# Six on-chip copies of a decoder layer's key stack issued from GpSimd's queue in place of SyncE's

**Profiler page.** The page is one execution under the profiler, slowest core; times in us unless marked ns, Lnnn a source line. Parts: engine busy times, 40 slices in busy tenths (PEclk is TensorE's granted clock), DMA queues, the critical chain, the costliest instruction groups (busy, mean ns, idle before and its releaser), DMA issues.

```text
span 149.6 us, 3832 instructions
## 1 busy us (share of the span) xinstructions
PE 143.1 (96%) x1427; PEld 123.6 (83%) x1427; DVE 101.0 (67%) x257; ACT 80.4 (54%) x182; POOL 74.2 (50%) x111
## 2 busy tenths in 40 slices
PE   6999999989998999999999999999999999999893
PEld 2468989978896988988876988898879979989792
DVE  0469996875685886967852876567687478649721
ACT  0587898665554575455634424444348976259200
POOL 3307463899000008889999988995940133100000
PEclk9999999999999999999999999999999999999999
DMA  3999846677999997733333100000032100031022
GB/s 113 354 293 350 305 129 180 177 181 202 242 211 307 309 243 182 269 130 133 130 134 130 59 0 7 0 0 0 25 96 67 31 2 0 4 103 35 0 70 70
DMA packets 11882, 19.73 MB, mean 132 GB/s; under 512 B 1972, under 2 KB 8820, under 8 KB 11608
## 3 DMA queue, kind: packets, MB, share of 16 engines
q1 hardware_dynamic: 11128, 18.53, 41.6%
q10 hardware_dynamic: 704, 0.90, 2.1%
q0 software_dynamic: 32, 0.07, 0.1%
HBM read 12.15 MB, written 0.92 MB: 87 GB/s over the span
## 4 chain that ended last, share of the span: by engine, by line
PE 70%; SPq 12%; DMA 5%; DVE 4%; ACT 3%; issue 3%; POOL 1%; ACTq 0%; POOLq 0%
PE bank L1107 12%; SPq L323 12%; PE bank L1091 11%; PE bank L1375 7%; PE bank L1332 6%; PE bank L1183 5%; DMA k_st<-part_s 5%; PE bank L1142 5%; PE bank L1393 4%; PE bank L1386 4%; PE bank L1221 3%; PE bank L1210 3%; PE bank L1229 2%; PE bank L1321 2%; PE bank L1199 2%
## 5 line engine op out<-in xcount | busy, mean ns | idle before, releaser
L573 ACT ACTIVATE pt_s<-bank 112x448 f32<-112x448 f32 x32 | 16.5, 543 | 13.2 <-PE bank L1210 13.1
L870 DVE TENSOR_REDUCE nmax<-bank 112x4 f32<-112x448 f32 x32 | 18.4, 615 | 1.4 <-PE bank L1199 1.4
L708 DVE BATCH_NORM_STATS2 stats<-x_s 112x6 f32<-112x256 f32 x24 | 9.6, 422 | 6.2 <-DMA x_s<-x 5.6
L1183 PE MATMUL bank<-k_st,q_st 96*112 96x112 bf16 x128 | 11.9, 215 | 1.1 <-DMA k_st<-part_s 0.7
L370 POOL TENSOR_SCALAR low_s<-w_s,thr 128x512 f32<-128x512 f32 x8 | 12.6, 1578 | 0.2 <-POOL thr L438 0.2
L371 POOL TENSOR_SCALAR w_s<-w_s,thr 128x512 f32<-128x512 f32 x8 | 12.5, 1568 | 0.0
L1332 PE MATMUL bank<-p2t_s,ctx_r 125*128 125x112 f32 x96 | 12.0, 275 | 0.0
L1183 PE MATMUL bank<-q_st,k_st 96*112 96x112 bf16 x128 | 11.9, 215 | 0.0
L1210 PE MATMUL bank<-ms_s,sel_s 128*112 128x112 bf16 x128 | 11.8, 214 | 0.0
L409 POOL TENSOR_TENSOR part_s<-rest_s,part_s 128x448 bf16<-128x448 f32 x8 | 8.3, 1042 | 6.9 <-ACT part_s L480 6.9
L646 ACT ACTIVATE h_s<-bank,b_s 128x448 f32<-128x448 f32 x16 | 10.2, 639 | 2.7 <-PE bank L1375 2.6
(11 more groups left out here) (142 smaller groups left out, 376.0 us busy)
## 6 DMA issues: line engine op xcount, KB each, us to landing
ctx_t<-ctx_cols SPq DMA_DIRECT2D x4, 750.0 KB, 17.5
ctx_r<-ctx_rows SPq DMA_DIRECT2D x4, 750.0 KB
w_s<-w_t SPq DMA_DIRECT2D x2, 1024.0 KB, 9.8
q_st<-part_s SPq DMA_DIRECT2D x12, 112.0 KB, 2.5
k_st<-part_s SPq DMA_DIRECT2D x12, 112.0 KB, 2.3
q_st<-part_s SPq DMA_DIRECT2D x6, 224.0 KB, 4.2
k_st<-part_s SPq DMA_DIRECT2D x6, 224.0 KB, 5.8
x_s<-x SPq DMA_DIRECT2D x2, 448.0 KB, 6.5
```

Source lines behind the costliest of these rows:

```text
L573: act.activation(pt_s[:, g, :, :], banks[2 + g % 2][0:S, 0:GH * S].rearrange("p (h s) -> p h s", h=GH), ACT.Exp, scale=DH ** -0.5).then_in ...
L870: dve.tensor_reduce(nmax[:, b % 2, GH * g:GH * g + GH], banks[score_bank(b, g)][0:S, 0:GH * S].rearrange("p (h s) -> p h s", h=GH), AX.X, ...
L1183: pe.matmul(banks[bank][0:S, S * i:S * i + S], of_head(left, b, GH * g + i), of_head(right, b, GH * g + i), start=(i == 0), stop=False)
```

**Timings so far.**

| what | value |
|---|---|
| median of 3 runs | 151.34 us (151.28 to 151.59) |
| the profiled execution | 151.44 us |
| span of its profile | 149.6 us |
| busy: TensorE / VectorE / ScalarE / GpSimd | 96% / 67% / 54% / 50% |
| granted TensorE clock | full in all 40 slices |
| DMA queue of SyncE (q1) | 18.53 MB, 41.6% of 16 engines' span |
| GpSimd's own queue (q0) | 32 packets, 0.07 MB |

**Task.**

```python
# x (8,112,256), ctx (8,375,256); 16 heads of 16; sparse mask j%32==0 or |i-j|<=64
x = x + attn(layernorm(x))             # qkv, scores, masked softmax, values, w_out, biases
x = x + xattn(layernorm(x), ctx, ctx)  # Wq, Wk, Wv, softmax over 375
x = x + ffn(layernorm(x))              # 256 -> 1024 gelu -> 256, ternary weights

# in attn:
qkv = x @ w_qkv + b_qkv
scores = einsum('bhid,bhjd->bhij', q, k) * dh ** -0.5
```

**Modification.** The six key copies of unit 1 leave SyncE's list. GpSimd issues the same six, on its own queue, after its eighth third part and before its next work. They count on a semaphore of their own, and whoever waited for unit 1 (TensorE before batch 2, SyncE before the context loads, GpSimd before the first ternary weight) now waits for both. Data, sizes and destinations are the same.

```diff
+        def wait_stacks(eng, unit):
+            if unit == 1:
+                eng.wait_ge(qk_ld[unit], 16 * COPIES)
+                eng.wait_ge(qk_pool, 16 * COPIES)
+            else:
+                eng.wait_ge(qk_ld[unit], 32 * COPIES)
...
             for unit in range(len(UNITS)):
                 for side, j in ((0, 0), (0, 1), (1, 0), (0, 2), (1, 1), (1, 2)):
-                    stack(unit, side, j)
+                    if (unit, side) != (1, 1):
+                        stack(unit, side, j)
             ffn_weights(1)
...
-            for of in qk_ld:
-                sp.wait_ge(of, 32 * COPIES)
+            for unit in range(len(UNITS)):
+                wait_stacks(sp, unit)
...
             for n in range(4, 8):
                 third_part(n)
+            for c in range(COPIES):
+                pool.wait_ge((p1_ok, p2_ok, p3_ok)[K_PARTS[c]], 4)
+                pool.dma_start(k_st0[c:QK:COPIES, 1].rearrange("p h t -> p (h t)"),
+                               part0_s[:, 1, K_PARTS[c], 1].rearrange("p k t -> p (k t)")).then_inc(qk_pool, 16)
             pool.wait_ge(xnp_ok, 2 * KD)
...
-            for of in qk_ld:
-                pool.wait_ge(of, 32 * COPIES)
+            for unit in range(len(UNITS)):
+                wait_stacks(pool, unit)
...
                 if b in (0, 2, HB):
-                    pe.wait_ge(qk_ld[b // 2], 32 * COPIES)
+                    wait_stacks(pe, b // 2)
```

More of the change, by code:

```diff
@@ L216, in build @@
             "xnp_ok xnt_ok qkp_ok p1_ok r1_ok p2_ok p3_ok vp_ok v_ok xb_ok")
-        qk_ld = sems("qk_ld0 qk_ld1 qk_ld2")
+        qk_ld, qk_pool = sems("qk_ld0 qk_ld1 qk_ld2"), sem("qk_pool")
         wa_p, wa_ok, ws_ok, wsp_ok, thr_sum, thr_mean, thr_ok, low_ok, tern_ok = sems(
```

**After the run.** The kernel now needs 3.6% more time.

The changed kernel takes 157.03 us (156.19 to 158.42, 4 runs) against 151.47 us (151.28 to 152.05, 4 runs) of the kernel before: a ratio of 1.0365, 95% interval 1.0315 to 1.0415. It is 5.6 us slower, where 1.3 us were forecast. The traced execution took 157.65 us, with a span of 155.8 us against 149.6. Medians in this document are over all runs of a kernel and ratios over its fast runs alone, since some executions fall in a slower state.

The account below looks back on a forecast made before the run. TensorE was taken to set the pace, running almost without a gap from batch 0 on. A 2.0 us wait before batch 2 less 0.7 us gained before batch 4 gave +1.3 us: 152.6 us, 8 times in 10 between 150.6 and 154.6.

Parts of the forecast that it names:

- The issue cost: On GpSimd, after its last third part ends at 29.37 us: six issues at about 1 us each, ending at 35.4 us.
- The prediction's way to the other side: Before batch 2: issues of 0.76 us, last landing at 35.5 us, only the gain left, 150.7 us; chance of faster 0.20.
- The landing: GpSimd's six copies beside unit 2's: 2.5 us or somewhat more, in at 37.8 us; TensorE stands 2.0 us before batch 2.
- What follows the stall: TensorE's work behind the 2.0 us wait before batch 2: all of it moves along, nothing further added.
- The gain of 0.7 us before batch 4: SyncE rid of six issues, unit 2 lands 3.8 us earlier; only TensorE's 0.68 us wait before batch 4 is saved.
- GpSimd's later work: Shifts by some 6 us; low part of output weight ends near 42.2 instead of 36.2 us; nothing added to the time.
- The sum: Whole kernel: +2.0 us wait before batch 2, less 0.7 us gain before batch 4, is +1.3 us; slower 0.73.

**Why the prediction had the direction and not the size.**

**The main cause.** The change lets SyncE put the copies of unit 2 (twelve of 224 KB, for batches 4 to 7) into flight 3.4 us earlier (28.8 us in place of 32.2), just when GpSimd issues the six of 112 KB that TensorE needs next, for batch 2. The 16 DMA engines are then full (a share of 0.96 at 32 to 34 us and 1.08 at 34 to 36, before 0.75 and 0.56), and the six take 3.6 to 7.9 us to land. With unit 2's copies held back, and nothing else changed, the same six copies on the same queue landed in 2.2 to 2.6 us and batch 2 started without a wait. With the six issued by ScalarE's hardware queue instead, beside the same large copies, they landed in 3.7 to 6.8 us, so it is not GpSimd's queue that is slow. In the changed kernel batch 2 started at 40.12 us and not at 35.82. With a stall of about that length (4.24 us idle) put in before batch 2, and all queues left alone, the kernel before took 157.67 us, beside 157.03 us of the changed kernel: the stall and what follows it are the whole loss. The Trainium skill, "DMA: Bandwidth & Descriptors", section "Issuing engines are not separate DMA queues", says that transfers of all issuing engines run on the same 16 DMA engines and interleave, so that a second issuer saves only issue time; these runs agree: the six moved copies landed late in GpSimd's queue and in ScalarE's.

**The issue cost, said to be about 1 us each.** It was 0.53 us each, 3.21 us for all six. This step erred on the dear side and is not the reason for the loss: the last issue began at 32.14 us, and with the 2.5 us to landing that it had when unit 2 was held back it would have been in by 34.7 us, ahead of batch 2. The prediction's way to the other side, issues of 0.76 us each, a landing of 2.3 us and then a gain of 0.7 us, had its first condition met, and more; it failed on the landing.

**The landing, said to be 2.5 us or somewhat more.** This step failed. The prediction saw that the copies would run beside larger ones, and yet took almost the landing time of SyncE's small copies with no second queue beside them (2.3 us, at a DMA share of 0.68 from 24 to 32 us). The trace before already hinted at the price of full engines: unit 2's own key copies, twice as large, landed in 5.8 us in the median, with the share at 0.91 to 1.15 from 38 to 50 us. The last of the six took 7.9 us and landed at about 40.05 us and not at 37.8, which makes the stall 4.3 us and not 2.0. The Trainium skill's fit for the software queue (same page, section "Anatomy of one DMA — SWDGE (gpsimd) path") is 2.0 us plus the bytes over 436 GB/s, for 112 KB an estimate of 2.3 us; the 2.2 to 2.6 us of the uncrowded copies agree, the 3.6 to 7.9 us of the crowded ones are up to three times that.

**What follows the stall, said to move along and no more.** This step failed too: it put the clock at nothing, without a reason. After the 4.03 us of idleness TensorE was granted 0.50 of its clock, the 1.2 GHz level, for some 6 us, and batch 2's scores took 7.69 us in place of 4.89: 2.8 us. With the standing time filled by matmuls that do nothing useful, the clock stayed full in every run and the scores took 4.92 us. The medians fell by only 1.0 us in both kernels in which a stall was filled this way (157.03 to 156.04 for the changed kernel, 157.67 to 156.65 for the one with a stall alone), and by time alone neither pair is clearly apart. In their traces 1.23 and 0.55 us went in a gap at batch 5 that has no wait in the program. On the other side, with unit 2 held back the one run at full clock took 153.0 us and the three at a mean clock of 0.978 to 0.989 took 156.26 to 156.93. So 2.8 us is what the half clock costs where it acts, and filling the stall gave back 1 to 2 us of it; where the rest went is only partly shown. The Trainium skill, "TensorE: Matmul & The Clock Gate", section "The HAM clock gate", has the throttled state as the default that activity releases. The traces of the idle and of the filled stall agree (0.50 and 1.00 of the clock behind them); the run of 153.0 us at full clock shows that a gap does not cost it every time.

**The gain of 0.7 us before batch 4, from unit 2 landing 3.8 us earlier.** The number came, the reason did not; that is luck. The wait is gone, and from batch 2's transpose to batch 4's start the changed kernel takes 54.33 - 47.81 = 6.52 us against 48.06 - 40.71 = 7.35, so 0.8 us. But unit 2's last copy, issued 1.6 us earlier, took 9.5 us and not 7.3, and was in at 48.6 us, before at 48.0. The wait went because TensorE reached batch 4 some 7 us later. With a stall put into the kernel before and no queue touched, it was gone as well.

**GpSimd's later work, said to cost nothing.** Right: the low part of the output weight was done at 39.5 us, 3.3 us later than before and not 6, and the first output projection came at 47.8 us.

**The sum.** Forecast was 2.0 - 0.7 = 1.3 us. The trace has 4.3 + 2.8 - 0.8 = 6.3 us; over all runs it is 5.6 us. Of the 5 us that the trace has more, 2.8 us are the clock and 2.3 us the longer stall. In the latter two errors partly cancel: the issues ended 2.8 us earlier than forecast (32.6 in place of 35.4 us), the last landing came 5 us later behind them (7.4 in place of 2.4 us).

**What to carry to other kernels.**

A second issuing engine buys issue time and no transfer capacity. Before moving transfers to it, look at what the freed queue will start sooner: if it is less urgent, it will run beside the urgent ones, so price their landing from rows where the DMA engines are full. The load can be added up first: here SyncE alone, with a copy of 112 KB every 0.64 us, kept the engines 0.68 busy; a second queue with one every 0.53 us would ask, by an estimate from these numbers, for some 0.8 more, 1.5 in all. And where TensorE is dense, count behind a stall of several microseconds a stretch at half clock as well, likely though not certain; in the trace here that was 4.3 us plus 2.8 us.

**What the runs showed that was not expected.**

- A GpSimd DMA issue of 112 KB took 0.53 us, less than SyncE's 0.60 us for the same copy; the single one in the trace before took 0.76 us.
- Single issues can be much longer than their neighbours: SyncE's copies, 0.60 us each as a rule, took up to 1.67 us in the changed kernel, ScalarE's 0.64 to 1.13 us. Full DMA engines alone do not explain it: the longest, 2.06 us, is in the kernel before at 33.4 us, with the DMA share at 0.75 and then 0.56. What makes it was not tried.
- Pulling the six copies forward to 22.4 us only moved the wait to batch 0 (1.80 us), at 155.26 us; holding unit 2 back moved it to batch 4 (2.88 us), at 156.45 us. In each case three of four runs had a mean clock below 1, and the fourth was the fastest (152.96 and 153.0 us).
- Both kernels whose stall was filled show a gap of 0.55 to 1.23 us in batch 5 that no wait explains. The filling alone is not its cause: the trace with the six copies issued early has one of 0.48 us there, that with ScalarE's queue one of 0.35 us, and neither was filled. It was not tried what makes it.
- The kernel before is not free of clock loss either: in two of its 14 runs beside the experiments the mean clock was 0.987, and they took 154.06 and 153.99 us where the others took 150.87 to 152.31.
